# Three interleaved streams of local-attention layers instead of two

### What is the reference?

```python
h = layernorm(x) * (1 + ca) + sa
x = x + ga * attn(h)                 # phase A: softmax(k v^T * temperature), 16 heads
h = layernorm(x) * (1 + cb) + sb
x = x + gb * ffn(h)                  # two local layers:
# def layer(x):
#   h = shift_token(x)               # second feature half moved down by one token
#   q, k, v = split(h @ wqkv)        # 8 heads of 64
#   q, k = rotary(l2norm(q) * qs, l2norm(k) * ks)
#   x = x + local_attention(q, k, v) @ wo      # windows of 64, each sees itself and the one before
#   h = layernorm(shift_token(x)) * lg + lb
#   a, g = split(h @ w1 + b1)
#   return x + (a * gelu(g)) @ w2 + b2
```

### What does the change do?

There are three streams, x with batches 0, 1, 2, 5, y with 3, 6 and z with 4, 7. To make room, the work buffer of a stream is halved: two of the four query tiles are rotated in the buffer `prT`, the two others in the places of key tiles 0 and 1 once those are transposed; `oT` shares the buffer of the transposed queries, and `up` that of the values. Stream z's `y` and `hs` are the places of x_sb's batches 0 and 1, so z starts after stream x has put out both. The weights and gate of phase A move to its own space. GpSimd copies the unshifted half of the input (32 times; before, ScalarE) and adds the last residual (8 times; before, VectorE). The norms of queries and keys use forms with two tensors.

The strings of `ORDER` and `BANKS` are new. TensorE's has 1166 steps before and after, 94 of them for each batch of local layers. Ahead of the first y step stand 201 x steps before and 132 after. Ahead of the first z step stand 189 x steps and 47 y steps: of the 620 steps of x, y and z that come from the first y step on, 104 lie ahead of the first z step and 516 from there on. Before, 551 steps of x and y come from the first y step on.

```diff
-STREAMS = 2
-BATCHES = [[0, 1, 2, 4, 6], [3, 5, 7]]
+STREAMS = 3
+BATCHES = [[0, 1, 2, 5], [3, 6], [4, 7]]
+GIVEN = 2
...
-            r["y"], r["hs"] = one("y", [D, T]), one("hs", [D, T])
+            if s == STREAMS - 1:
+                r["y"], r["hs"] = (x_sb[:, b].rearrange("p j f -> p (j f)") for b in BATCHES[0][:GIVEN])
+            else:
+                r["y"], r["hs"] = one("y", [D, T]), one("hs", [D, T])
-            r["work"] = one("work", [P, 2 * J * INNER])
+            r["work"] = one("work", [P, J * INNER])
...
-        oT = [w[:, 0:PAIRS * T].rearrange("p (c t) -> p c t", c=PAIRS) for w in work]
+        oT = qT2
...
+        def qk_of(s, i, w):
+            if w == 0 and i < PT_SLOTS:
+                return prT[s][:, i].rearrange("p w n -> p (w n)")
+            i = i if w else i - PT_SLOTS
+            return work[s][:, INNER * i:INNER * (i + 1)]
...
         def enter_wait(eng, s, k):
             if s and k == 0:
                 a_over(eng)
+                if s == STREAMS - 1:
+                    eng.wait_ge(out_ready[0], GIVEN)
...
+            def b_shift(s, k, l, half):      # GpSimd; ScalarE's is removed
+                y_done(pool, s, k, l, half)
+                pool.tensor_copy(hs[s][0:W, :], y[s][0:W, :]).then_inc(hs_low[s], 1)
+
+            def b_out(s, k):                 # GpSimd; VectorE's add is removed
+                b_done(pool, s, k, ("yT",))
+                pool.tensor_tensor(gated[s], gated[s], x_sb[:, BATCHES[s][k]], ALU.add).then_inc(out_ready[s], 1)
...
             def b_rotate(s, k, l, n):        # VectorE
                 i, w = ROTATIONS[n]
                 dve.wait_ge(sq_ready[s], (k * L + l) * 2 * J + n + 1)
+                if w == 0 and i >= PT_SLOTS:
+                    b_see(dve, s, k, ("kT", l, i - PT_SLOTS))
+                elif w == 0 and l == 0:
+                    passed(dve, stored[s], 16 * k)
...
-                dve.scalar_tensor_tensor(v, v, NORM_MIN2, clamp[:], ALU.max, ALU.mult).then_inc(ss_all[s], 1)
+                b_link_of(s, k)(dve.tensor_tensor(v, v, least[:], ALU.max))
+                dve.tensor_tensor(v, v, clamp[:], ALU.mult).then_inc(ss_all[s], 1)
...
-            merge([a_stream(), b_stream(0), b_stream(1)], ORDER["PE"])
+            merge([a_stream(), b_stream(0), b_stream(1), b_stream(2)], ORDER["PE"])
```

More of the change, by code:

```diff
@@ L63 @@
 LN_CHAIN = 2 + 3
-B_CHAIN = LN_CHAIN + (2 * 2 + LN_CHAIN) * L
+B_CHAIN = LN_CHAIN + (3 * 2 + LN_CHAIN) * L
 ORDER = {
     "PE": (
[L69 to L80, removed]
@@ new lines @@
+        "aaaaaaaaaaaaaaaaaaaaaaaaaaaaaaaaaaaaaaaaaaaaaaaaaaaaaaaaaaaaaaaaaaaaaaaaaaaaaaxaaaaaaaaaaxaaaxxaaaxx"
+        "aaxxxaaaaxxaaaaaaaaaxxaaaaaxxxxaaaaaaaaaaaaaaaaxaaxxxaaaaaaaaaaaaaaaaaaaaaaaxxaaaxaaxaaaaaaaaaaaaaaa"
+        "aaaaaaaaaaaaaaaaaaaaaaaaaaaaaaaaxxxaaxaaaaaaaaaaaaaaaaaaaaaaaaaaaaaaaaaaaaaaaaaaaaaaxxaxxaaxaxaaaxaa"
+        "axaaaxaaaaaaxaaaaaaxaxxxxxxaaxaaaaaxaaxxxxxaaxaxaaxxaaaaaaaaxaxxxaxxaaaaaaaaaxxxxaaaaaaxxaaxxxxaxxaa"
+        "aaaaxxxaaxaaxaaxxaaaaaxaxaaaaaaxaaaaaxaxxxxxxaaaxaaaaxaaaaaaaaaxaaxxaxxxaxaaaaxaxxxaaaaaaxxxxxxaaaaa"
@@ new lines @@
+        "aaaaaaaxxaaaxxaaaaaaxxaaaxaaxxxxaxaxaxxxaxxxxxyxyyyyyyyxyyxxxxxxyxyyyyxxxxxxxxxxyyxxxxxxyyyyxyxxxyxx"
+        "yyyxxyxxxyxxyxxyxyxxxyyxxyyyxyyxxxxxxxyxyxyyyyyyxyzxxzzzzzzzzzzxxxxxzzxxzzzzxyyyyyyyyyzzzzxzzxxxzxxz"
+        "yzzzzzzzzxxzzxxzxzxzxxxzxyxxxyyyzyxxxzzzzzxzyzxxyyxzxzzxzyyzzzzzxzyyxxxxxzzxzzzxzyyyxxxxzxxzxzyyzxzx"
+        "xzyyxxzyyxxyzzxyzzzxzyyzzyzyzzxxxxyzxzxzxyxxzxyyyyyyzyzzyzzzzxxxyzxxyzxyyyxxyyzxyyyyxzzzzzzzzzzxyyxz"
+        "zyyyyxzzxxzxxxxzxzzzxzyzyyzyxyyxxzxxxyxxxyxxzyzzzyyxxyyxxxzxzzzyyzyzzxzyyzxzxxyzxxyyzxxxxyzxxxzzzzyz"
@@ L81 @@
+        "xzyyzzzzzzzzzzyyxyyxyxxxzzxyzzxzzyxyyzyzyyzzyzzxyyxxxxzxxyyyxyyyzxxxxxxxyxxxzzzyyyyyzzxxzzxxxxyyyyzz"
+        "yzxyxyxxyyxzxyyzzxxxzxyxxyxyxzxyxxzyxxzxzzxzyzxyyyyyyzxyxxyxxxxzxx"
     ),
     "DVE": (
-        "aaaaaaaaaaaaaaaaaaaaaaaaaaaaaaaaaaaaaaaaaaaaaaaaaaaaaaaaaaaaaaaaaaaxaaaaaaxaaaaaaaaaaaaaaxaaaaaaaaaa"
-        "aaaaaaaaaaaaaaxaaaxaaaxxaaxxaxxxaaaxaaxaxaaaaaaaaaaxaaaaaaxxaaxaxxxaaaxaxxaaxxxaaaaxxxaaxaxaaxaaxaaa"
-        "aaxaaaaaxaxaaaxaxaaaaaaaaaaaaxxxaaaaaaxaxaaaaaxxxxaxaaaxxxaaxaxxaaxaaaaaaaxaaaaaaaaxxxxaxxxxxaaxxxaa"
@@ L86 @@
[L86 to L94, removed]
+        "aaaaaaaaaaaaaaaaaaaaaaaaaaaaaaaaaaaaaaaaaaaaaaaaaaaaaaaaaaaaaaaaaaaxaaaaaaxaaaaaaaaaaaaaaxaaaaaaxaaa"
+        "xxaaaaaxaaaxxaxaaaaxaaaaaaaaxxaaaxaaaxaaaaaaaaaaxaaaaaaaaaaaaaaaaaaaaaaaaxxaxxxxaaaaaaxaaaaaaaaaaaaa"
@@ new lines @@
+        "aaaaaaaaaaaaaaaaaaaaaaaaaaaaaaaaaxxxaxxaaaaaaaaaaaaaaaaaaaaaaaaaaaaaaaaaaaaaaaaaaaaaaaxxaaxxxaxaaxaa"
+        "aaaaaaxaaaxaaxaaaxaaaxaaaxxxaaaxaxaaaaxaaxaxaxaaaxxaaaxxaaaaaaxaxaxaaaxaaaaaaxaaaaaaxxaaxxaxxxxaxaxx"
+        "xaaaaxxxxaxaxaaaaxaaaaxaaxxaaaaaxaxaaaaaxxxaaaxaaaaaaxaaxaaxaaaaxaaxaxaaxaaaxaxaaxxxaaaaxaaxaaaxaaaa"
+        "xaaaaaaxaaaaaaaxxaxxxxaaaxxxxxaaxxxaxxxaxyxyxxxyxyxyyyyyxxxyyxxyyxxxxyxxxxyxxxxyyyxyyxxyyyxxxxyxyxxx"
+        "xxyyyxxxxxyyxxyyyxyxxyxyxyyxxxyyxxxzxyyyzxyyzxzzzzzzzzxzxzxzxxzxxyyzzzzzyzzzxyxzzzzxyzyzzxzzzyyzzxxx"
@@ L95 @@
+        "zxxxxxzzxxzxxzxxxyxxxyxyzzzyzzxxzxxxzxzzyzzzzxxyyzxyyyyzxzxyyyzxxxxzyyxzzyxxzzxzzyzyxyyyzzyzzzxzzyxz"
+        "zzyxzyyzxyxxzyxxxxzxzxxzzyyyyyyzzyxxxxzxyzxxxzzyxzxyyzyxyyzzzzyzzxzxyxzxzyzyzxxzxyyxxxzzxzyzzxyyzzzx"
+        "yyyyxxxyxxyyzxxyyyzzzzyxyxxzzxzzzyyyzzyyzzzxzxxzyxxxxyyxxxyxyxxxzzzxzzzzzzzzyxxyyxxzyzyxzxyzxzxzxyxy"
+        "yzyzzzzyyyxxxzzyzxxyyxyxxxzxxzzyzzxyyxyyzzyyxzzzyxzxyyxyyyzyyxyyxyxyzxxxxxzzxxzyxxxzxxyxxxxyyyxyxzxx"
+        "zzxyyxyzyyxxxzxx"
     ),
     "ACT": (
-        "aaaaaaaaaaaaaaaaaaaaaaaaaaaaaaaaaaaaaaaaaaaaaaaaaaxaaaaaaxaaaaaaaaaaaaaaaaaaxaaxaaaxxxaxxxxaaxxaxxaa"
@@ L98 @@
[L98 to L106, removed]
+        "aaaaaaaaaaaaaaaaaaaaaaaaaaaaaaaaaaaaaaaaaaaaaaaaaaxaaaaaaxaaaaaaaaaaxxaxxxaaxxxaaaxxaaxaaaaxaxaxxaax"
@@ new lines @@
+        "aaaxaxaaaaaxaaaxxaxaaaaaaaaaaaaaaxxaxaxxaaaxaaaaaaaaaaaaaaaaaaaaaaaaaaaaaaxxaxaxaaaaaaaaaaaaaaaaaaaa"
+        "aaaaaaaaaaxaxxxaxaaxaaaaaaaaaaxaaxaaxaaaaxaxaxxxxaxxaxxaaxaaxaaaxxaxxaxaaxaxxxaaaxaaaxxxaaxxxxaxxxaa"
+        "aaxxxaaxaaxxaaaaaaaxaxaaxaaaaaaaaxaaxaaxaxxxaxxaxaaxxxaxaxaxxaaxxaaaxaaaaaxxaaxxaxaaaxxaxxxxaaxxxxax"
+        "xxxxxyyyxyyyyyxyyyxyyyyyyxxxxxxxxxyxyxyxxxxxyyxxyyxyxxxyyxxxyyxxxyyxxyxxxxyxxyyxxyyyyyxxxyyxyzxzxxzz"
+        "zzzzzzzzzxxxxzzxxzzzxyyyxzzxyzzyzzyxyyzzzxzzxzxxyyzzzzxxzyzzzxxzxxzxxxxxxxyxzxyyxxzyxyxzxyyxxyyzzzzy"
@@ L107 @@
+        "xyzzzzxzzzxzzyzyzzyyyzzxyxyxzxxxzxzyzxyxxxzyzzxxzyyxzzyzzyxxzzyyzzxzzxzxxxxzyxxxxxyxxzyzzyxxyxxxyxxy"
+        "yzyxyyzxyyyyzyzzzzzzzzzzyyzzxyyyxzzxzzzyyzzzzyxyzyyxzzxyxyxxzxzxxyxxyyyzxxyzzyxyxzxxzxyyxzzxzzyyyzzx"
+        "yxxxyzxxxzxxxxyxzxxyxzzzzzzzzzyxxxzzxxzzyzzzzzyyxyzyzyyzzyxzyyyxzyyyzzzyyzxxyyxxxxxyxxxzyyyxzzyzyxxz"
+        "xzyxxzyyxxyzyyzyxxyxxyyyzxxyxxxxxyzxyxxxxzxxxxyzyyxxx"
     ),
     "POOL": (
-        "aaaaaaaaaaaaaaaaaaaaaaaaaaaaaaaaaaaaaaxaxaxxaxxxxxxaxxaxxaxaaxaaaaxaxaxxaxaxaxaxaaaaaaaaaaaaaaaxxxxa"
@@ L110 @@
[L110 to L114, removed]
+        "aaaaaaaaaaaaaaaaaaaaaaaaaaxaaaaaaxaxxaaxaxxaxxaxxaaxxaaxxxaxaaaaaaaaaaaaxxaaxaaaaaaaaaaaaaaaaaxxaaaa"
@@ new lines @@
+        "aaaaaaaaaaaaaxaxxaaaaxaaaaaaxaxaaxxxaxaxxaxxaxxaxaxxxxaaaaaxxxxaxaxxaxaaaaxaaaaaaaxaaxaaxxaxaxaxxxxa"
+        "xxxaxaaxxxaxaaaaxxaxxaxxaxaxxyyyyyyyyyxyyyyxxxxxxxxxxyxyxyyxxxxyyyxxxyxxyxxyxyyxyxxyzxzzzzzzzzzzzxxz"
+        "xxzzzzxxxxxyzyzzxyyxzzyzxxzxxzyyyyyxxxzxxxyxyxyyzyyzxzzzzzzzzzzyyzxyyzzxzxzxxyxxzxxyzxyzzxyxzxzzxxxx"
+        "yzxxzxxyxxyxzyxyzyyyzzzzyzxzyyyyzzzzzyzyzzzzyyyyxzxzzxyyxxxyxyxxxzxzxxyyzxzxzyxyxxzxxyxxxxzzzzzzxxzy"
+        "zzzzzyzxzzzyzyyzyyyyyyzyzxyxyyyyxxxxzzxxxxxxyyyxzzyxxxxyzyyyxxxzxxxxxyxyzx"
@@ L115 @@
     ),
     "SP": (
-        "aaaaaaaaaaaaaaaaaaaaaaxaaaaaaaaaaaaaaaaaaxaaaaaaaaaaxaaxaaaaaaaaaaaaaaaaaaxxxyxyxyxyxyxyxyxyxy"
+        "aaaaaaaaaaaaaaaaaaaaaxaaaaaaaaaaaaaaaaaaaaaaaaaaaaaaaaaaaaaaaxaaaaaaaaaaxxyxxzxyzxyzzxyxzyxyzx"
     ),
@@ L120 @@
 BANKS = (
[L121 to L131, removed]
+    "0123424024024023502350135023550224602640240240240240254024602450424602406240124062045205230404140602"
+    "4010235035023062460623401530520420420420426402502402350235013502350240240240240623253052042604260422"
+    "0426042042042042604516350523025320254015315002413203202460234605163505230350322650340250254014025035"
+    "2450236536024601304613053052306024602406623456246024602402540263526024260456204266010452052052015240"
+    "5240240260452404240101707070121013172107312032012107060107065707670577070765264026104052602645025726"
+    "4076706567676576576767650670107601760171017656061674641546260376155452426450206362445247542376565020"
+    "7206172417607234037560176716070107016512726053072672565276265032150213050320157014350615673502564063"
+    "2710705675076071737017204172650212015201206245046506570574076065475370435071571614017032057607267070"
+    "1010730605723720127302431530715314027606124361067261017017013767260723604763263716430103010301264167"
```

(112 more changed lines are left out.)

### What does the profiler show before the change?

The page is one execution under the profiler, slowest core; times in us unless marked ns, Lnnn a source line. Parts: engine busy times, 40 slices in busy tenths (PEclk is TensorE's granted clock), DMA queues, the critical chain, the costliest instruction groups (busy, mean ns, idle before and its releaser), DMA issues.

```text
span 1258.6 us, 23985 instructions
## 1 busy us (share of the span) xinstructions
PE 1020.1 (81%) x8124; PEld 521.6 (41%) x8124; DVE 950.0 (75%) x1945; ACT 919.7 (73%) x2782; POOL 507.8 (40%) x578
## 2 busy tenths in 40 slices
PE   2677877896887888878687988897898887889897
PEld 2232233332532343334235535544654553464473
DVE  3789887888679878977786588577668769857855
ACT  1799879887977798798757757755766765785684
POOL 5112162225312531432067256335726725643750
PEclk8699989998998899999989998998999899899999
DMA  6542214041130231310001101101101100110110
GB/s 203 166 132 67 67 34 123 9 127 39 35 93 17 76 89 35 92 38 2 9 0 36 27 1 31 31 9 38 31 2 30 30 11 9 30 31 1 30 32 17
DMA packets 28008, 59.17 MB, mean 47 GB/s; under 512 B 6192, under 2 KB 6384, under 8 KB 26736
## 3 DMA queue, kind: packets, MB, share of 16 engines
q1 hardware_dynamic: 27120, 56.33, 16.1%
q10 hardware_dynamic: 768, 1.31, 0.3%
HBM read 23.98 MB, written 18.87 MB: 34 GB/s over the span
## 4 chain that ended last, share of the span: by engine, by line
PE 31%; DVE 22%; ACT 11%; POOL 5%; issue 4%; ACTq 0%; DVEq 0%; POOLq 0%
PE psum L508 6%; PE psum L564 4%; PE psum L554 4%; DVE neg_max L1169 4%; PE psum L583 3%; ACT rot_work L978 3%; ACT E L885 3%; DVE rot_work L1236 3%; PE psum L543 3%; DVE work L1232 3%; DVE ss L1240 2%; POOL work L813 2%; PE psum L533 2%; PE psum L459 2%; PE psum L589 2%
## 5 line engine op out<-in xcount | busy, mean ns | idle before, releaser
L885 ACT ACTIVATE E<-psum,neg_max 128x512 f32<-128x512 f32 x512 | 349.0, 722 | 70.3 <-DVE neg_max L1169 52.4
L1169 DVE TENSOR_REDUCE neg_max<-psum 128x2 f32<-128x1024 f32 x256 | 308.2, 1215 | 54.8 <-PE psum L450 53.1
L805 POOL TENSOR_TENSOR work<-work,rot_work 128x512 f32<-128x512 f32 x128 | 162.6, 1271 | 182.4 <-DVE rot_work L1236 182.3
L978 ACT ACTIVATE rot_work<-psum,neg 128x128 f32<-128x128 f32 x512 | 185.7, 417 | 33.0 <-DVE neg L1258 23.5
L450 PE MATMUL psum<-v_rows,k_rows 64*128 64x512 f32 x512 | 129.0, 509 | 93.8 <-ACT E L885 64.6
L508 PE MATMUL psum<-wqkv_sb,hs 128*128 128x512 f32 x384 | 193.2, 644 | 8.9 <-DVE hs L1226 5.1
L818 POOL TENSOR_TENSOR rot_work<-rot_work,rz 128x512 f32<-128x512 f32 x128 | 132.8, 1043 | 166.7 <-DVE rz L1263 166.5
L783 POOL TENSOR_TENSOR qz<-qT,rz 128x32 f32<-128x32 f32 x128 | 30.9, 241 | 311.0 <-DVE rz L1173 306.5
L459 PE MATMUL psum<-E,qz 128*32 128x512 f32 x1024 | 147.9, 652 | 2.5 <-POOL qz L783 2.5
L450 PEld LDWEIGHTS psum<-v_rows,k_rows 64*128 64x128 f32 x512 | 52.0, 194 | 227.4 <-issue 101.0
L813 POOL TENSOR_TENSOR work<-work,rn 128x512 f32<-128x512 f32 x128 | 133.0, 1051 | 27.5 <-DVE rn L1128 27.3
(11 more groups left out here) (122 smaller groups left out, 1670.6 us busy)
## 6 DMA issues: line engine op xcount, KB each, us to landing
k_rows<-k_scr SPq DMA_DIRECT2D x128, 64.0 KB, 1.9
work<-v_al SPq DMA_DIRECT2D x16, 512.0 KB, 4.4
v_rows<-v_scr SPq DMA_DIRECT2D x124, 64.0 KB, 1.9
work<-v_al SPq DMA_DIRECT2D x16, 384.0 KB, 6.0
k_scr<-hi SPq DMA_DIRECT2D x16, 256.0 KB, 3.0
k_scr<-lo SPq DMA_DIRECT2D x16, 256.0 KB, 3.4
v_scr<-hi SPq DMA_DIRECT2D x14, 256.0 KB, 2.9
v_scr<-lo SPq DMA_DIRECT2D x14, 256.0 KB, 3.4
```

The lines of the kernel that those rows point to most:

```text
L805: pool.tensor_tensor(qk[s][:, i, w, :], qk[s][:, i, w, :], sinp[s][:, n % 2, :], ALU.add).then_inc(rot_sum[s], 1)
L885: act.activation(E[:, (b * NG + g) % E_RING, 2 * half + m, :], pair[:, m], ACT.Exp, bias=neg_max[:, n, m:m + 1], accum_out=z[:, n, m:m + 1 ...
L978: last = act.activation(pr[s][:, u % PR_SLOTS, w, :], bank[:, 2 * W * w:2 * W * (w + 1)], ACT.Exp, bias=neg2[s][:, u, w:w + 1], accum_out= ...
L1169: dve.tensor_reduce(neg_max[:, n, :], pair, AX.X, ALU.max, negate=True).then_inc(max_ready, 1)
```

### How long did it take before?

| | |
|---|---|
| time, median of 3 runs | 1259.12 us (1258.51 to 1259.34) |
| profiled execution: its time, its span | 1260.61 us, 1258.6 us |
| TensorE busy (matmul) | 1020.1 us, 81% |
| VectorE busy | 950.0 us, 75% |
| ScalarE busy | 919.7 us, 73% |
| GpSimd busy | 507.8 us, 40% |
| granted TensorE clock, mean | 0.937 |

### Did it help?

New time over old: 0.9607, so faster.

The changed kernel takes 1209.07 us (1207.48 to 1211.5, 4 runs) against 1258.82 us for the kernel before in the same comparison: a ratio of 0.9607, 95% interval 0.9589 to 0.9625, or 50 us less. The forecast was 1228 us with a range of 1197 to 1257.

A forecast was written before the change was run, and what follows sets the result against it. The prediction took two long chains through four engines, none full, to leave TensorE 15% idle. Phase A 577, two streams 119 and three streams 535 us sum to 1231, with clock 1228 us; range 1197 to 1257.

The forecast's parts named there:

- no engine was full: Local layers before: TensorE 84 to 87% busy, VectorE 70 to 77%, ScalarE 63 to 69%, GpSimd 44 to 54%.
- a third stream fills the gaps: Local layers with three streams: TensorE rises to 94% busy, a step takes 1.037 us, 516 steps take 535 us.
- a step holds 0.975 us of TensorE work: Local layers: TensorE work in each step, out of 1.145 us a step with two streams.
- 3 us, for the clock: A steadier TensorE is granted a little more clock than 0.91 to 0.97, taking the sum from 1231 to 1228 us.
- the stretch with two streams after phase A keeps the old pace: Between phase A and stream z's start: 104 steps at the old pace, 119 us.
- phase A gets shorter by some 50 us: First attention: 69 steps fewer, 67 us of TensorE, shorten it by some 50 us, to 577 us.
- phase A's own chain of scores, maxima and exponentials: Strongest way to slower: this chain sets phase A, which does not shorten, 1281 us in all; chance of slower 0.17.
- the offloads to GpSimd and the norm forms need no price: GpSimd's 32 half copies and 8 residual adds cost at most 51 us of a half-idle engine; unpriced. Norm forms not mentioned.

### Why was the prediction right, and where it was off?

The main cause is the third stream, in the order made for it. Two chains through four engines left TensorE 15% idle in the local layers; with a third chain interleaved a TensorE step (one entry of its fixed list) there takes 1.018 us instead of 1.145 us, 516 x 0.127 = 66 us over the stretch with three streams, or 56 us if matmuls are counted instead of steps. Its waits for the results of other engines ahead of the transposes of probabilities, queries and keys fell from 55 to 20 us. Moving the third stream's steps behind the other two, with all else in its order, took the kernel from 1209 to 1496 us (one run): its 188 steps take 367 us alone. Interleaved they add 80 us against the other two streams left alone in that order, and 152 us if those two could keep the pace of the kernel before.

- That no engine was full, and that a third stream fills the gaps: right. TensorE's busy share rose from 84.6% with two streams to 90.8% with three. The prediction had put 94%, which was too high.
- That a step holds 0.975 us of TensorE work whatever runs beside it: off. It held 0.969 us before (533.7 / 551) and 0.925 us with three streams (477.2 / 516). That is 0.044 us on 516 steps, 23 us, where the prediction had allowed 3 us, for the clock. The granted clock rose from 0.95 to 0.97 of full speed, which is worth some 10 of the 23 us (2% of 516 x 0.969). Another part is no speed at all: these steps hold fewer matmuls, 8.51 each against 8.66. The clock's part shows in the projections, whose median is 592 ns in both kernels: their mean was 646 ns in the local layers before, with the slowest at 1193 ns, and is 609 ns (168 of them) and 626 ns (96) with three streams. The lighter steps and the lower busy share went opposite ways, so the stretch with three streams took 525.3 us where 535 were forecast.
- That the stretch with two streams after phase A keeps the old pace, 119 us for 104 steps: nearly right, 123.8 us, in which about seven steps more were done.
- That phase A gets shorter by some 50 us when 69 steps of the first stream are taken out of it: the direction was right and the size was the largest error of the sum. It ended at 557.5 us instead of 627.5 (the 626.3 us that the prediction calls its end is the start of the last add), 70 us earlier and not at 577. The prediction held part of the 69 steps' time back for phase A's own chain of scores, maxima and exponentials, but the phase shrank in step with the work in it: TensorE, VectorE and ScalarE were 78, 80 and 80% busy over it before and 76, 81 and 82% after. More than the 69 steps left it: the local layers after it hold 76 matmuls more than the lists put behind the first step of stream y, against 26 before, which is some six steps more and explains some 6 us of the 20. The rest stays open, and that phase A's own chain sets no limit is not shown: after the change the maxima make 23% and the exponentials 14% of the path followed back through the phase. The offloads are not the reason: three streams without them ended phase A at 563.0 us, two streams with them at 630.0.
- The 70 us are not a gain by themselves, since the 69 steps come back later. At the two-stream pace of 1.145 us they would have cost 79 us. It is the pace of three streams that turns the shift into a gain: the local layers after phase A hold 620 steps instead of 551 and take 649.1 us instead of 631.1.
- That the offloads to GpSimd and the norm forms need no price: right for three streams, wrong for two. With the third stream but without these parts the kernel took 1211.98 us, against 1209.07 us with them; put alone on the two-stream kernel they made it about 13 us slower (1269.57 against 1255.99 us). A busy share of about 50% was no proof that GpSimd has room. The likely reason is that the copies and adds stand in the middle of the two chains (GpSimd waited 28 us for finished residuals ahead of one group of copies there), and that with three chains such a wait has other work beside it; this was not tested by itself.
- The sum: 577 + 119 + 535 = 1231, less 3 us for the clock, was forecast, and 557.5 + 123.8 + 525.3 = 1206.6 us is the span after. Phase A makes 20 of the 25 us between 1231 and 1206.6.

What stays open is how much of the 50 us belongs to the quality of the new order. The same changed kernel with three streams in an order laid out by a simple rule took 1321 us, 112 us more than the change and 64 us more than the kernel before beside it (1257.15 us). So a third stream in a worse order loses. By that one rule two streams took 1370 us, so the third is worth 49 us there as well; the best order that two streams could have with these buffers was not found.
